# A recurrence swept in rounds, and the end of the kernel: starts read in place, matmuls of no use ahead, residual by group, the convergence judge behind the stores

### What is the reference?

```python
t = _to_tokens(x)                      # rows of 128, normalised by _ln_t
Wx = jnp.einsum('bti,hi->bth', x, W)
flat = Wx.reshape(B * T, H)
mean, var = jnp.mean(flat, axis=0), jnp.var(flat, axis=0)
Wx = ((flat - mean) * jax.lax.rsqrt(var + BN_EPS) * gamma + beta).reshape(B, T, H)
def step(yt, wx_t):
    yt = jax.nn.sigmoid(wx_t + yt @ V.T)
    return (yt, yt)
_, ys = jax.lax.scan(step, y0, jnp.swapaxes(Wx, 0, 1))     # y0 = 0
...
t = t + ffn(_ln_t(t))                  # residual
```

### Which lines change?

There are five parts. GpSimd's addition of g0 follows group by group behind the second normalisation (its 25th group waits for the first state of the recurrence). Four matmuls of 512 columns, whose result nothing reads, stand ahead of the recurrence on TensorE. The main sweep's first matmuls read the last states in place (three matmuls for a group: one column of zeros, 31 columns, 224 columns); the copies to `start_a`, which only the judge still reads, go to GpSimd, and ScalarE waits for them before it overwrites the last states. The transposes, the additions and the stores come ahead of the judge. If the judge asks for more sweeps, the results are subtracted again, the sweeps run, and the results are added and stored anew.

```diff
@@ -67,6 +67,7 @@
 
 LAG_LN, LAG_TR, LAG_MV, LAG_W, LAG_WX, LAG_BN = 6, 7, 8, 9, 10, 12
 STEPS, BURN = 16, 8
+G0_EARLY, WARM = 24, 4
 GUESS = 0.5
 Q = H // STEPS
 CHUNKS = TB * Q
@@ -423,8 +424,12 @@
 
             return states[:, :, bass.ds(j, 1), TB * g:TB * g + TB]
 
-        def start(g):
-            return start_a[:, :, TB * g:TB * g + TB].unsqueeze(2)
+        def start_kept(g):
+
+            a, b = TB * g, TB * g + TB
+            last = y_s[:, :, STEPS - 1, a:b]
+            yield start_a[:, 1:Q, a:b], last[:, 0:Q - 1, :]
+            yield start_a[:, 0, a + 1:b], last[:, Q - 1, 0:TB - 1]
 
         def sums(g, dj):
             return PS[:, g + GR * dj, 0:Q * TB].rearrange("d (q j t) -> d q j t", q=Q, t=TB)
@@ -434,7 +439,7 @@
             for i in range(1, n):
                 turn(i)
 
-        def recur(e, sweep, starts=None, judge=None):
+        def recur(e, sweep, results=None, judge=None):
 
 
             def looped(n, turn):
@@ -442,21 +447,25 @@
                     turn(i)
 
 
-            sweep(0, 0, STEPS - BURN, unrolled)
-            if starts:
-                starts(BURN)
-            sweep(1, BURN, 0, unrolled)
+            sweep(0, STEPS - BURN, unrolled)
+            sweep(BURN, 0, unrolled)
             rounds = BURN + STEPS
+            if results:
+                results(0)
             if judge:
                 judge(rounds)
             e.wait_ge(S("judged"), 1)
             again = e.value_load(FLAG[0:1, 0:1], min_val=0, max_val=1)
             with e.If(again > 0):
+                if results:
+                    results(1)
+                e.wait_ge(S("stored"), 16 * G4)
+                e.wait_ge(S("result"), 2 * G4)
                 with e.Fori(0, CHUNKS - 1) as i:
-                    if starts:
-                        starts(i * STEPS + rounds)
-                    sweep(i + 2, i * STEPS + rounds, 0, looped)
+                    sweep(i * STEPS + rounds, 0, looped)
                 e.wait_ge(S("state"), GR * (rounds + STEPS * (CHUNKS - 1)))
+                if results:
+                    results(2)
             e.wait_ge(S("state"), GR * rounds)
 
         scalar_engine = nc.scalar
@@ -510,10 +519,18 @@
                 rows = slice(XR * c, XR * c + XR)
                 sp.dma_start(x_t[:, rows, :], xn_tok[:, rows, :]).then_inc(S("xt_in"), 16)
 
-            for g in range(G4):
-                sp.wait_ge(S("result"), g + 1)
-                sp.dma_start(out_row[:, 4 * g:4 * g + 4, :],
-                             a0[:, 4 * g:4 * g + 4, :]).then_inc(S("stored"), 16)
+            def results(turn):
+                for g in range(G4):
+                    sp.wait_ge(S("result"), turn * G4 + g + 1)
+                    sp.dma_start(out_row[:, 4 * g:4 * g + 4, :],
+                                 a0[:, 4 * g:4 * g + 4, :]).then_inc(S("stored"), 16)
+
+            results(0)
+            sp.wait_ge(S("judged"), 1)
+            again = sp.value_load(FLAG[0:1, 0:1], min_val=0, max_val=1)
+            with sp.If(again > 0):
+                results(2)
+                sp.wait_ge(S("stored"), 16 * G4 * 2)
             sp.wait_ge(S("stored"), 16 * G4)
 
 
@@ -606,12 +623,19 @@
                     pool.tensor_tensor(a0[:, v, :], a0[:, v, :], m1[:, v, :], ALU.add).then_inc(S("xm"), 1)
 
             pool.wait_ge(S("g0"), 1)
-            pool.wait_ge(S("ln2_act"), G4)
-            pool.wait_ge(S("ln2_dve"), LN2_DVE[-1])
             for g in range(G4):
+                pool.wait_ge(S("ln2_act"), g + 1)
+                pool.wait_ge(S("ln2_dve"), LN2_DVE[g])
+                if g == G0_EARLY:
+                    pool.wait_ge(S("state"), 1)
                 v = slice(4 * g, 4 * g + 4)
                 pool.tensor_tensor(a0[:, v, :], a0[:, v, :], g0[:, v].unsqueeze(2).to_broadcast([128, 4, W]),
                                    ALU.add).then_inc(S("x1_g0"), 1)
+
+            for g in range(GR):
+                pool.wait_ge(S("state"), GR * (BURN - 1) + g + 1)
+                for o, last in start_kept(g):
+                    pool.tensor_copy(o, last).then_inc(S("start_kept"), 1)
 
 
         @block.tensor
@@ -891,15 +915,23 @@
             pe.wait_ge(S("bn"), G4)
             mm(PS[:, 7, 511:512], v_t, ones[:, 0:1]).then_inc(S("v_sum_filled"), 1)
 
-            def sweep(n, k0, j0, turns):
+            for k in range(WARM):
+                mm(bank(5), v_t, CST[:, 0:512])
+
+            def from_last(g):
+
+                a, b = TB * g, TB * g + TB
+                last = y_s[:, :, STEPS - 1, a:b]
+                mm(PS[:, g, 0:1], v_t, s("zero"))
+                mm(PS[:, g, 1:TB], v_t, last[:, Q - 1, 0:TB - 1])
+                return mm(PS[:, g, TB:Q * TB], v_t, last[:, 0:Q - 1, :])
+
+            def sweep(k0, j0, turns):
 
                 for dj in range(0 if j0 == 0 else 1, 2):
                     for g in range(GR):
-                        if dj:
-                            pe.wait_ge(S("state"), GR * k0 + g + 1)
-                        else:
-                            pe.wait_ge(S("start"), n * GR + (g + 1))
-                        mm(sums(g, dj), v_t, at(y_s, g, j0) if dj else start(g)).then_inc(S("vy"), 1)
+                        pe.wait_ge(S("state"), GR * (k0 + dj - 1) + g + 1)
+                        (mm(sums(g, dj), v_t, at(y_s, g, j0)) if dj else from_last(g)).then_inc(S("vy"), 1)
 
                 def turn(i):
                     for dj in range(2):
@@ -909,19 +941,22 @@
 
                 turns((STEPS - j0) // 2, turn)
 
+            def results(turn):
+                for g in range(G4):
+                    if turn or g >= 8:
+                        pe.wait_ge(S("result"), turn * G4 + g - 7)
+                    if turn == 0 and g < 2 * GR:
+                        pe.wait_ge(S("state"), GR * (BURN + STEPS - 1) + max(1, g + 1 - GR))
+                    for j in range(4):
+                        last = tr(PS[:, g % 8, 128 * j:128 * j + 128],
+                                  y_s[:, :, :, 4 * g + j].rearrange("d q j -> d (q j)"))
+                    last.then_inc(S("yt_filled"), 1)
+
             def judge(p):
                 pe.wait_ge(S("gap"), 1)
                 tr(PS[0:1, 0, 0:128], s("gap")).then_inc(S("gap_filled"), 1)
 
-            recur(pe, sweep, None, judge)
-
-            for g in range(G4):
-                if g >= 8:
-                    pe.wait_ge(S("result"), g - 7)
-                for j in range(4):
-                    last = tr(PS[:, g % 8, 128 * j:128 * j + 128],
-                              y_s[:, :, :, 4 * g + j].rearrange("d q j -> d (q j)"))
-                last.then_inc(S("yt_filled"), 1)
+            recur(pe, sweep, results, judge)
 
 
         @block.scalar
@@ -1110,6 +1145,8 @@
 
                 def turn(i):
                     for dj in range(2):
+                        if dj and j0 == 0 and type(i) is int and 2 * i + dj == STEPS - 1:
+                            act.wait_ge(S("start_kept"), 2 * GR)
                         for g in range(GR):
                             act.wait_ge(S("vy_wx"), i * (2 * GR) + (GR * (k0 + dj - 1) + g + 1))
                             act.activation(at(y_s, g, i * 2 + (j0 + dj)), sums(g, dj),
@@ -1179,6 +1216,7 @@
 
             dve.memset(s("eps_c"), LN_C_EPS)
             dve.memset(s("eps_t"), EPS)
+            dve.memset(s("zero"), 0.0)
             dve.wait_ge(S("basis_in"), 16)
             dve.tensor_reduce(fold, ident.rearrange("p (i t) -> p t i", t=TB), AX.X, ALU.add)
             dve.wait_ge(S("x_in0"), 16)
@@ -1451,7 +1489,6 @@
                 if i % 4 == 1 and 0 <= i // 4 - 1 < XC:
                     ln_coefs(i // 4 - 1, "ln2_coef")
 
-            dve.memset(start_a, 0.0).then_inc(S("start"), GR)
             dve.memset(start_b[:, 0, 0:NT:TB], 0.0)
 
             dve.wait_ge(S("bn"), G4)
@@ -1481,16 +1518,6 @@
                             add_z(g, dj, i * 2 + (j0 + dj))
 
                 turns((STEPS - j0) // 2, turn)
-
-            def starts(k):
-
-
-                for g in range(GR):
-                    dve.wait_ge(S("state"), k * GR + (g + 1 - GR))
-                    a, b = TB * g, TB * g + TB
-                    last = y_s[:, :, STEPS - 1, a:b]
-                    dve.tensor_copy(start_a[:, 1:Q, a:b], last[:, 0:Q - 1, :])
-                    dve.tensor_copy(start_a[:, 0, a + 1:b], last[:, Q - 1, 0:TB - 1]).then_inc(S("start"), 1)
 
             def judge(k):
 
@@ -1511,12 +1538,16 @@
                 link(TS(sc[0:1, 63:64], sc[0:1, 63:64], TOL * TOL, None, ALU.is_le))
                 TS(FLAG[0:1, 0:1], sc[0:1, 63:64], -1.0, 1.0, ALU.mult, ALU.add).then_inc(S("judged"), 1)
 
-            recur(dve, sweep, starts, judge)
-            for g in range(G4):
-                dve.wait_ge(S("yt_filled"), g + 1)
-                dve.wait_ge(S("x1_g0"), g + 1)
-                v = a0[:, 4 * g:4 * g + 4, :].rearrange("h t w -> h (t w)")
-                TT(v, v, bank(g % 8), ALU.add).then_inc(S("result"), 1)
+            def results(turn):
```

(9 more changed lines are left out.)

### What does the profiler show before the change?

One profiled execution on the slowest core, in us unless ns is written; L12 is line 12 of the kernel. 1 busy time (PEld: TensorE's weight loads), 2 busy tenths in 40 slices (PEclk: granted clock), 3 DMA queues, 4 the chain that ended last, 5 costly groups with the idle time before them and its releaser, 6 DMA issues.

```text
span 486.8 us, 7018 instructions
## 1 busy us (share of the span) xinstructions
PE 359.3 (74%) x2385; PEld 280.4 (58%) x2385; DVE 349.1 (72%) x954; ACT 263.1 (54%) x530; POOL 232.1 (48%) x268
## 2 busy tenths in 40 slices
PE   0169989998949999999916748666775557996790
PEld 0169967784529998799915724233332244664790
DVE  3689312798969645999586577777887369799790
ACT  0778743520227963555312147888889858597000
POOL 1499950000039949986111957666660599000000
PEclk9989999999969998999966957999989959799795
DMA  8999894998130007979980000000000000000599
GB/s 211 266 302 304 224 305 124 205 294 373 41 133 1 1 1 88 130 92 175 111 100 2 1 0 1 2 0 0 1 1 0 1 0 0 1 2 0 146 286 260
DMA packets 60692, 50.93 MB, mean 105 GB/s; under 512 B 4512, under 2 KB 54096, under 8 KB 59632
## 3 DMA queue, kind: packets, MB, share of 16 engines
q1 hardware_dynamic: 40928, 41.79, 29.4%
q0 software_dynamic: 16512, 8.39, 14.1%
q10 hardware_dynamic: 3216, 0.30, 0.6%
HBM read 30.45 MB, written 16.88 MB: 97 GB/s over the span
## 4 chain that ended last, share of the span: by engine, by line
DVE 38%; PE 27%; POOL 14%; ACT 9%; issue 5%; ACTq 3%; DMA 1%; DVEq 0%; SPq 0%
PE PS L620 24%; POOL BIG L566 8%; DVE PS L1468 7%; DVE BIG L1262 4%; DVE SML L1156 4%; PE PS L624 3%; DVE BIG L1436 3%; POOL BIG L606 3%; ACT BIG L1083 2%; POOL BIG L601 2%; DVE BIG L1519 2%; ACT SML L389 2%; DVE SML L1450 2%; ACTq L965 2%; DMA BIG<-xn_rows 1%
## 5 line engine op out<-in xcount | busy, mean ns | idle before, releaser
L620 PE MATMUL PS<-CST,BIG 128*128 128x128 f32 (+6 forms) x994 | 130.5, 327 | 22.6 <-ACT BIG L979 9.9
L620 PEld LDWEIGHTS PS<-CST,BIG 128*128 128x128 f32 (+1 forms) x994 | 115.4, 203 | 41.8 <-issue 13.7
L624 PE MATMUL PS<-CST,BIG 128*128 128x128 f32 (+1 forms) x326 | 53.9, 313 | 52.2 <-ACT SML L389 24.3
L624 PEld LDWEIGHTS PS<-CST,BIG 128*128 128x128 f32 (+1 forms) x326 | 43.9, 187 | 73.9 <-issue 54.6
L579 POOL COPY BIG<-BIG 128x512 f32<-128x512 f32 x24 | 30.2, 1307 | 74.8 <-DMA BIG<-xn_rows 71.2
L1156 DVE BATCH_NORM_STATS2 SML<-BIG 128x6 f32<-128x128 f32 x256 | 53.4, 279 | 6.1 <-DMA BIG<-in_x 4.8
L620 PE MATMUL PS<-BIG 128*128 128x128 f32 (+2 forms) x450 | 53.5, 368 | 2.6 <-DVE BIG L1262 2.1
L601 POOL TENSOR_TENSOR BIG<-BIG,SML 128x512 f32<-128x512 f32 x32 | 33.2, 1038 | 45.7 <-DVE SML L1176 27.9
L620 PE MATMUL PS<-BIG,SML 128*128 128x256 f32 (+3 forms) x214 | 49.1, 440 | 5.8 <-ACT BIG L1104 5.8
L389 ACT ACTIVATE BIG<-PS 128x512 f32<-128x512 f32 (+3 forms) x59 | 33.0, 571 | 33.7 <-PE PS L620 26.9
L1083 ACT ACTIVATE BIG<-BIG,SML 128x128 f32<-128x128 f32 x112 | 46.1, 486 | 3.9 <-DVE SML L1176 3.9
(11 more groups left out here) (210 smaller groups left out, 513.1 us busy)
## 6 DMA issues: line engine op xcount, KB each, us to landing
xn_rows<-BIG SPq DMA_DIRECT2D x8, 1024.0 KB, 7.5
BIG<-xn_rows SPq DMA_DIRECT2D x8, 1024.0 KB, 9.1
BIG<-in_x POOLq DMA_DIRECT2D x8, 1024.0 KB, 11.1
out_x<-BIG SPq DMA_DIRECT2D x32, 256.0 KB, 3.6
BIG<-wy_rows SPq DMA_DIRECT2D x16, 192.0 KB, 5.4
BIG<-BIG SPq DMA_DIRECT2D x16, 192.0 KB, 4.0
BIG<-in_L_conv_mixer_w SPq DMA_DIRECT2D x2, 544.0 KB, 6.5
CST<-in_const SPq DMA_DIRECT2D x1, 547.5 KB, 8.8
```

Of the source, the lines that this page charges most:

```text
L620: return pe.matmul(o, l, rhs, start=start, stop=stop, **k)
L624: return pe.matmul(o, i, ident[0:n, 0:n], is_transpose=True, start=True, stop=True)
```

### What were the times without the change?

| What | Value |
|---|---|
| Time, median of 3 runs | 487.41 us (486.02 to 488.27) |
| Span of the profiled execution, first to last instruction | 486.8 us |
| Mean granted TensorE clock over the span | 0.904 |
| Busy over the span: PE, DVE, ACT, POOL | 359.3, 349.1, 263.1, 232.1 us |
| Bytes read and written in HBM | 30.45 MB, 16.88 MB |
| Stores of the result | 32 of 256 KB |
| Window 380 to 390 us, PE / DVE / ACT / POOL busy, clock | 5.62 / 4.62 / 7.76 / 7.39 us, 1.00 |
| Window 410 to 420 us, the same | 5.70 / 8.05 / 3.44 / 4.55 us, 0.70 |
| Window 430 to 440 us, the same | 10.00 / 9.98 / 9.89 / 0.00 us, 1.00 |
| Window 450 to 460 us, the same | 6.90 / 6.49 / 0.00 / 0.00 us, 0.66 |

### What happened to the run time?

Change in run time: -2.5%.

The changed kernel took 475.31 us (median, 473.51 to 476.04) against 486.81 us for the kernel before: the ratio is 0.9751, with a 95% interval of 0.9724 to 0.9778, or 12.1 us; the two medians differ by 11.5 us. The profiled execution is the fastest of the four (473.51 us, span 471.4 us), so its stretches add up to more than the medians differ by.

What follows compares the result with a forecast made beforehand. VectorE was taken to set the recurrence, and the stores, with DMA engines full, the end. Sum: 487.4 - 7.4 - 5.5 - 2.8 + 2 = 473.7 us; predicted 473.5 us, range 469.5 to 478.5 us.

Steps and rivals of the forecast that it cites:

- The judge: At the end: with the judge behind the stores, the first store comes forward and some 7.4 us go; judge (5 us) fits under stores.
- estimate of 1 us for transposes and addition: At the end, between the recurrence's last addition and the first store: 1 us for transposes and addition, with the judge behind.
- Between the sweeps: From the copies' start to the judge: 7.2 us lost; reading in place removes copies, extra matmuls cost about 1.7 us; gain 5.5 us.
- Ahead of the recurrence: At the recurrence's start: full clock cuts 5.22 us to 2.6 us; surplus matmuls take the shorter coefficient chain's gain; net 2.8 us.
- The second normalisation: GpSimd working inside it may lengthen VectorE's small operations, which ScalarE waits for; cost put at 2 us.
- the bad case of the prediction: Second normalisation: every coefficient chain stretched about 1 us an operation, over 13 us lost, then about 490 us; slower 0.02.

### Why was the prediction right in its time and wrong in one of its causes?

**The main cause.** The gain of 12.1 us (ratio 0.9751) comes from two places. At the end, the stores start before the judge and not behind it. That is worth 6.8 us: with the judge put back ahead of the stores, the ratio to the kernel before went from 0.975 to 0.989. Between the sweeps, VectorE's first copy of the starts no longer waits for GpSimd, and TensorE no longer restarts at half clock behind that wait. Adding the residual by group, made alone on the kernel before, removed this and took the time from 488.61 to 482.63 us, 6.0 us. The two sum to 12.8 us, which is the measured gain within the intervals. On top of them, reading in place and the surplus matmuls add nothing that stands clear of the noise. But reading in place, made alone on the kernel before, also removed the loss between the sweeps and gained 4.9 us, so what each of the two is worth depends on which is made first. The changed kernel without the residual part was not run.

**The judge: right.** The prediction read that the stores set the end and that the first one would come 7.4 us nearer to the last addition of the recurrence. It did, from 8.3 to 0.9 us, the stores from the first to the end took 32.2 us instead of 31.5 us, and the judge ended at 462.9 us, 8.5 us ahead of the end. So 0.8 of the 7.4 us were given back under the stores; the run with the judge put back ahead measured 6.8 us. The estimate of 1 us for transposes and addition held (0.9 us).

**Between the sweeps: right in size, wrong in cause. This is the step that failed.** The prediction put the 7.2 us lost there on VectorE's copies of the starts, and credited reading in place with 5.5 us. The stretch did shrink by 5.8 us. But with VectorE's copies put back into the changed kernel, and nothing read in place, the time was 474.92 us, not more than the 475.31 us without them (ratio 0.9730 against 0.9751). The two copies of a group last 0.28 and 0.16 us there. In the kernel before, the first one lasted 3.73 us, until GpSimd had ended its additions of the residual, and TensorE, without a matmul for 4.3 us, came back at a clock of 0.50 (1.2 GHz) and took 6.23 us for 14 instructions, 445 ns each where the steady part has 234 ns.

The wait makes 3.4 us of the loss. The clock makes some 3.0 us, an estimate: 14 times the 211 ns between 445 and 234 ns. With the residual by group alone the stretch shrank by 6.3 us, which is close to their sum. The change removes this loss twice over: GpSimd is done in time, and VectorE has nothing there that waits for it. Reading in place alone, with GpSimd as before, took the time from 487.45 to 482.59 us; on top of the residual by group it is worth nothing that can be measured.

That the term of 5.5 us came out is partly luck: the loss was not the copies' own time, and in this change another part had removed it already. The evidence was in the trace of the kernel before: 3.64 us of the chain of waits lay on the copies' line, and the prediction did not compare that with the length of a single copy.

The Trainium skill, page "SBUF — State Buffer", section "Who interferes with whom", says that a VectorE instruction with two inputs in SBUF contends with a GpSimd instruction that reads SBUF, that a copy in a two-port mode contends with GpSimd too, and that whoever issues first has the shared ports for its whole instruction while the other is blocked. For two inputs in SBUF the traces agree: two such operations of VectorE on one column took 0.96 us beside GpSimd's additions of 1.04 us and 0.16 us without them, while a third right behind them, with an input in PSUM, took 0.16 us beside the same GpSimd. The recurrence's additions, with one of their tensors in PSUM, took 0.49 us with or without it. The copy was held for longer than one instruction, and here the measurement decides: it outlasted three of GpSimd's additions in the one profile that has it.

**Ahead of the recurrence: right in sum, the shares the other way round.** The prediction counted on the clock for 2.6 us and let the surplus matmuls use up the gain of the shorter coefficient chain, net 2.8 us. The chain from the last statistics to the first sigmoid went from 5.6 to 2.8 us: 1.8 us of it by the idle GpSimd, which the residual by group alone also gave, and the rest with a memset of 0.91 us that the change drops. The surplus matmuls gave nothing that stands clear of the noise. Without them the kernel took 476.84 us (ratio 0.9768 against 0.9751): 0.8 us more, uncertain by 1.8 us, so the 2.6 us that the prediction gave to the clock are at the very edge of what the runs allow. In three profiles, those with the judge put back ahead, with the copies put back and with the residual behind the first state, the granted clock from 390 to 395 us was 0.66 to 0.77, TensorE was held for 5.4 to 5.6 us and the first matmul of the recurrence comes 2.2 us after its state. In the profile of the changed kernel the clock there was 1.00 and they took 3.9 us, and the 1.6 us by which that first sweep is shorter than the others (14.3 against 15.95 us) come from there. Why the clock differed between these executions is open.

**The second normalisation: the cause right, the size too small.** The prediction put 2 us on GpSimd's work inside it. It cost 3.3 us in the profiles: one coefficient chain of four operations that ScalarE waits for went from 0.71 to 3.79 us. With all of the residual behind the first state of the recurrence the loss was gone, and the kernel took 473.03 us, a ratio of 0.9672 against 0.9751. Only the last of the chains was hit, as the residual's additions start when the rest of GpSimd's work is over; that is why the bad case of the prediction, every chain stretched and 13 us lost, did not come.

**The sum.** In the order of time, the profile differences from the second normalisation on, read at the usual length of the first sweep (15.95 us in place of 14.3) are +3.3 - 2.8 - 0.3 - 5.8 - 7.4 + 0.8 = -12.2 us, and 12.1 us were measured. The prediction's terms add up to -13.7 us; most of the difference is the normalisation, taken 1.3 us too small, and the 0.8 us by which the stores took longer. The prediction also took VectorE to set the pace of the recurrence. The traces do not decide this: the chain of waits lies on VectorE before (15 additions in 6.72 us, 0.448 us each) and on TensorE after (210 instructions in 46.66 us, so 0.44 us for the two that belong to one addition). No term of the sum hangs on it.

### What carries over to other kernels?

Before a loss is put on the instruction that ends it, compare that instruction's own length with its twins. Here one copy of 3.73 us stood beside three of 0.28 us: it was a wait for another engine, and the engine whose work ended at the same moment was the one to move. In this kernel background work of GpSimd cost nothing beside additions of VectorE that read and write PSUM, and 3 us beside one chain of small operations in SBUF on which another engine waited. Two parts of a change that remove the same wait are worth it once, so each is to be measured alone and on top of the other.

### What was not expected of the hardware?

VectorE's wait of 3.4 us for GpSimd cost TensorE about as much again by the clock, some 3.0 us by the estimate above. After 4.3 us without a matmul the granted clock was 0.50, and 14 instructions ran at 445 ns each; after 0.86 us without one (copies put back, GpSimd idle) it stayed at 1.00. Surplus matmuls of 512 columns meant to hold the clock took 3.9 us in one profile and 5.4 to 5.6 us in three others, where the granted clock beside them was 0.66 to 0.77 instead of 1.00, and in these three the first useful matmul had to wait behind them. A single VectorE copy stayed blocked for 3.4 us, over more than three back-to-back additions of GpSimd; in the profile of the changed kernel small operations were each held for about one addition (0.85 to 1.07 us). Why the copy was held longer is open: no run varied its shape.
